# A three-layer interaction network: layer 2 follows layer 1 by five units instead of six

**Trace summary.** One profiled execution on the slowest core, in us unless ns is written; L12 is line 12 of the kernel. 1 busy time (PEld: TensorE's weight loads), 2 busy tenths in 40 slices (PEclk: granted clock), 3 DMA queues, 4 the chain that ended last, 5 costly groups with the idle time before them and its releaser, 6 DMA issues.

```text
span 1215.4 us, 17030 instructions
## 1 busy us (share of the span) xinstructions
PE 1190.5 (98%) x6517; PEld 486.9 (40%) x6517; DVE 1153.9 (95%) x557; ACT 648.9 (53%) x882; POOL 709.1 (58%) x721
## 2 busy tenths in 40 slices
PE   5999999999999999999999999999999999999998
PEld 5433443454434333333333333333333333333365
DVE  5789899998999999999999999999999999999994
ACT  3744354565554666556565555556655555665431
POOL 7757677858767574756657485665747562220202
PEclk7999999999999999999999999999999999999999
DMA  7699999999788787888878788887887987777730
GB/s 166 177 253 238 248 223 239 237 231 227 225 233 221 230 230 230 227 221 238 236 219 228 224 231 232 235 230 217 232 230 228 215 241 229 227 222 214 216 105 1
DMA packets 71226, 264.50 MB, mean 218 GB/s; under 512 B 28869, under 2 KB 37727, under 8 KB 40618
## 3 DMA queue, kind: packets, MB, share of 16 engines
q1 hardware_dynamic: 52632, 255.12, 75.4%
q0 software_dynamic: 15872, 4.09, 3.3%
q10 hardware_dynamic: 2642, 4.20, 1.5%
HBM read 259.14 MB, written 4.20 MB: 217 GB/s over the span
## 4 chain that ended last, share of the span: by engine, by line
PE 71%; POOL 14%; issue 8%; DVE 4%; ACT 1%; DMA 1%; POOLq 0%; ACTq 0%; DVEq 0%
PE accs L1020 53%; POOL emb L408 10%; PE l0w L973 7%; DVE prod L868 4%; PE l0w L933 3%; PE xe L1051 2%; PE xe L1029 2%; DMA emb<-in_tbl,idx 1%; PE l0w L916 1%; PE l0w L967 1%; POOL x3f L467 1%; POOL sq_last L427 1%; POOL zin L447 1%; PE accs L1016 0%; POOL zin L452 0%
## 5 line engine op out<-in xcount | busy, mean ns | idle before, releaser
L1020 PE MATMUL accs<-prod,w2s 128*64 128x512 f32 x2016 | 930.6, 594 | 0.7 <-DVE prod L868 0.5
L1020 PE MATMUL accs<-prod,w1s 128*64 128x512 f32 x2016 | 927.9, 593 | 0.0
L868 DVE TENSOR_TENSOR prod<-kept,xe 128x2048 f32<-128x2048 f32 x256 | 583.7, 2280 | 25.4 <-PE accs L1020 10.6
L868 DVE TENSOR_TENSOR prod<-kept,xp 128x2048 f32<-128x2048 f32 x256 | 582.9, 2278 | 7.2 <-ACT xp L628 7.2
L408 POOL DMA_INDIRECT emb<-in_tbl,idx x496 | 473.4, 954 | 173.8 <-issue 118.1
L1020 PEld LDWEIGHTS accs<-prod,w1s 128*64 128x64 f32 x2016 | 272.4, 137 | 430.3 <-issue 389.1
L1020 PEld LDWEIGHTS accs<-prod,w2s 128*64 128x64 f32 x2016 | 269.5, 137 | 40.7 <-issue 17.9
L603 ACT ACTIVATE sq<-l0w 128x1024 f32<-128x1024 f32 (+1 forms) x128 | 129.5, 1012 | 173.6 <-PE l0w L933 135.7
L973 PE MATMUL l0w<-sq,u 128*64 128x512 f32 x532 | 156.3, 593 | 4.2 <-ACT sq L603 3.8
L467 POOL TENSOR_TENSOR x3f<-x3f 64x512 f32<-64x512 f32 x31 | 39.5, 1276 | 177.9 <-ACT x3f L668 177.8
L651 ACT ACTIVATE xe<-accs 64x512 f32<-64x512 f32 (+1 forms) x130 | 73.1, 562 | 106.9 <-DVE prod L868 105.7
(11 more groups left out here) (122 smaller groups left out, 627.8 us busy)
## 6 DMA issues: line engine op xcount, KB each, us to landing
kept<-x_rows SPq DMA_DIRECT2D x252, 512.0 KB, 4.4
kept<-x_rows SPq DMA_DIRECT2D x450, 256.0 KB, 5.3
emb<-in_tbl,idx POOLq DMA_INDIRECT x496
x_rows<-x3f ACTq DMA_DIRECT2D x31, 128.0 KB
kept<-in_small SPq DMA_DIRECT2D x1, 562.5 KB
kept<-in_small SPq DMA_DIRECT2D x1, 546.9 KB
prod<-in_w_all SPq DMA_DIRECT2D x1, 512.0 KB, 7.0
w1s<-in_w SPq DMA_DIRECT2D x4, 128.0 KB
```

The lines of the kernel that those rows point to most:

```text
L868: nc.vector.tensor_tensor(prod[layer][:, q % BUFS[layer], :, :], kept[:, q % KEPT, :, :], xp[layer][:, :].unsqueeze(1).to_broadcast([128, ...
L1020: last = mm(accs[64 * (layer - 1):64 * layer, s % 2, :], wk[layer][:, t, :], prod[layer][:, q % BUFS[layer], i, :], start=t == 0, stop=t = ...
```

**Starting point.**

- time, median of 3 runs: 1215.66 us (1215.57 to 1217.88)
- time of the profiled execution: 1217.23 us
- its span in the trace: 1215.4 us
- TensorE matmul busy: 1190.5 us (98%)
- VectorE busy: 1153.9 us (95%)
- GpSimd busy: 709.1 us (58%)
- ScalarE busy: 648.9 us (53%)
- TensorE clock granted, mean: 0.993
- DMA: 264.50 MB, mean 218 GB/s
- chain that ended last: PE 71%, POOL 14%, issue 8%, DVE 4%

**Computes.**

```python
e = jnp.stack([tbl_0[ids[:, 0]], ..., tbl_31[ids[:, 31]]], axis=1)   # 2048 x 32 x 16
x0 = xk = e
outs = []
for W in (W0, W1, W2):                       # 64 outputs each
    xk = jax.nn.relu(jnp.einsum('bmd,bhd,mhk->bkd', x0, xk, W))
    outs.append(jnp.sum(xk, axis=2))
z = jnp.concatenate(outs, axis=1)
h = jnp.concatenate([z, dense_ctx], axis=1)
h = jnp.maximum(h @ W_top1 + b_top1, 0.0)
h = jnp.maximum(h @ W_top2 + b_top2, 0.0)
y = h @ W_top3
```

**Patch.** The offset OFF goes from 6 to 5, so the loop has 261 trips instead of 262, and layer 2's products and matmuls of a unit stand one trip earlier. The eviction of x2 of block s, which stood at (4s + 4, 3) for even s and (4s + 5, 0) for odd s, stands at (4s + 4, 0) for both. The second group of copied rows is n % 8 == 5 in place of 4, and the copies stand at other steps. The pieces of the dense network for the last groups move one trip earlier, and GpSimd's halving of the last squares (`halve_last`) comes one trip earlier, ahead of the splits.

```diff
-OFF = 6
+OFF = 5
...
-COPIED = [n for n in range(40, UNITS) if n % 8 in (3, 4)]
-COPY_AT = {(n - 4, 3) if n % 8 == 3 else (n - 3, 0): n for n in COPIED}
+COPIED = [n for n in range(40, UNITS) if n % 8 in (3, 5)]
+COPY_AT = {(n - 3, 3) if n % 8 == 3 else (n - 3, 2): n for n in COPIED}
...
-    LAST_GROUP - 2: [(238, 2), (241, 2), (245, 2), (248, 2), (249, 2), (250, 2), (251, 2), (252, 0), (252, 2)],
-    LAST_GROUP - 1: [(253, 0), (253, 2), (254, 0), (254, 2), (255, 0), (255, 2), (256, 2), (257, 3), (259, 0)],
+    LAST_GROUP - 2: [(238, 0), (240, 2), (244, 2), (247, 2), (248, 2), (249, 2), (250, 2), (251, 0), (251, 2)],
+    LAST_GROUP - 1: [(252, 0), (252, 2), (253, 0), (253, 2), (254, 0), (254, 2), (255, 2), (256, 3), (258, 0)],
...
-        at[(4, 0) if s == 0 else (4 * s + OFF - 2, 3) if s % 2 == 0 else (4 * s + OFF - 1, 0)] = s
+        at[4 * s + OFF - 1, 0] = s
...
+                if n % 8 == 0 and HALVES <= n // 8 + 1 < PAIRS:
+                    halve_last(n // 8 + 1)
                 if 2 <= t < BT and n % 16 == SPLIT_AT[t][0] + 1:
                     split_rest(t)
                 if 2 <= t < BT and n % 16 == SPLIT_AT[t][1] + 1:
                     split_low(t)
-                if n % 8 == 1 and HALVES <= n // 8 + 1 < PAIRS:
-                    halve_last(n // 8 + 1)
...
                     if (n, i) in X2S:
                         take_x2(X2S[n, i])
-                    if i == 0 and (n, i) in COPY_AT:
-                        copy_rows(COPY_AT[n, i])
...
-                    if i == 3 and (n, i) in COPY_AT:
+                    if (n, i) in COPY_AT:
                         copy_rows(COPY_AT[n, i])
```

**Estimate beforehand.** TensorE was taken to set the steady pace, 4.44 us a unit against VectorE's 4.40. Saved trip 3.4 plus earlier x2 1.2, with 0 in the head, made 4.6 us less: 1211.0 us, range 1207.0 to 1215.5.

**After the run.** The edit saved 0.65% of the run time.

The changed kernel takes 1208.51 us (median of 7 runs, 1208.02 to 1213.44) against 1216.03 us before (7 runs on the same chip): ratio 0.9935, interval 0.9914 to 0.9955, 7.5 us less. The forecast was 1211.0 us (1207.0 to 1215.5), faster.

What follows compares the result with a forecast made beforehand.

Steps and rivals of the forecast that it cites:

- The saved trip: Tail, where TensorE sets the pace: one trip less, eight layer-2 records 0.43 us apart, saves 3.4 us.
- the added product: Head: layer-2 product (2.2 us) falls into VectorE's 3.30 us wait for x1 at 68.94 us; layer 1 loses 0.
- Moving x2 ahead of the split of tile 2: At 137.51 us, VectorE's 3.35 us wait for x2: eviction moves from (20, 3) to (20, 0), about 1.2 us back.
- The eviction was to come about 1.2 us late: Each block: x2's eviction waits for TensorE, delaying one product about 1.2 us; two product buffers should hide it from TensorE.
- The other side: VectorE's slack is 0.17 us a block; 0.35 us never made up costs 63 blocks 11 us: 1222 us; slower 0.14.

**Why the prediction was right, and where it was off.**

The main cause of the measured gain (7.5 us, ratio 0.9935) is twofold. One trip of the loop with layer 2 alone is gone from the tail, which is 4.40 us shorter (21.17 to 16.77 us in the traces). And long waits of VectorE for x2 in the first 400 us are gone, because x2 no longer stands behind late work in ScalarE's queue; layer 1 takes 4.95 us less. Two smaller differences between the two traces, a start 1.88 us later and an end 1.38 us shorter, vary from trace to trace whatever the kernel. The forecast, 4.6 us less, was short by 2.9 us; most of that lies in the second half, where 1.2 us was counted. The second half needs no shorter lag: with offset 6 kept and only the halving and one x2 moved ahead, layer 1 became 5.04 us shorter in the trace and the time fell by 3.0 us (ratio 0.9974, 0.9958 to 0.9989). The shorter lag, in turn, pays only with the new order: with the offset alone changed the kernel took 1284.15 us, 5.6% more than before.

- **The saved trip was forecast at 3.4 us, from eight layer-2 records 0.43 us apart; the tail gave 4.40.** The mechanism was right and the term was too small. TensorE in the tail, before and after, from its last layer-1 matmul on:

```profile
1188.65 1.88 PE L1020 MATMUL accs<-prod,w2s 128*64 128x512 f32 x4
1189.95 0.43 PE L1051 MATMUL xe<-h,wt 128*64 128x128 f32 x2
1190.37 1.02 PE L1020 MATMUL accs<-prod,w2s 128*64 128x512 f32 x2
1190.81 0.43 PE L1051 MATMUL xe<-h,wt 128*64 128x128 f32 x2
1191.23 0.59 PE L1020 MATMUL accs<-prod,w2s 128*64 128x512 f32 x1
1191.66 0.60 PE L1051 MATMUL xe<-h,wt 128*64 128x128 f32 x4
1192.09 3.17 PE L1020 MATMUL accs<-prod,w2s 128*64 128x512 f32 x7
...
1195.10 1.02 PE L1020 MATMUL accs<-prod,w2s 128*64 128x512 f32 x2
...
1195.96 0.59 PE L1020 MATMUL accs<-prod,w2s 128*64 128x512 f32 x1
```

```profile
1185.05 2.74 PE L1018 MATMUL accs<-prod,w2s 128*64 128x512 f32 x6
...
1187.63 1.02 PE L1018 MATMUL accs<-prod,w2s 128*64 128x512 f32 x2
...
1188.49 0.59 PE L1018 MATMUL accs<-prod,w2s 128*64 128x512 f32 x1
```

  Before there are 17 records of layer 2 alone, 7.31 us from the first start to the last; after there are nine, 3.44 us. Eight of them at 0.43 us are the 3.44 us of the forecast. The dense-network matmuls (line 1051) at 1189.95 and 1190.81 us leave the spacing at 0.43 us; the four at 1191.66 us hold the next record up by 0.43 us, and no such group stands between the nine. That makes 3.87 us. The last 0.53 us lies ahead of these records: TensorE began its last layer-1 matmul 8.49 us after VectorE began its last layer-1 product before, and 7.96 us after the change. The runs agree: with the dense network's last pieces left in their places the shorter offset gave a tail of 17.36 and 17.56 us, so 3.6 to 3.8 us go with the trip itself, and 0.6 to 0.8 us with the other parts of the change.
- **In the head the added product was to cost layer 1 nothing, since it falls into a wait of 3.30 us for x1.** So it did, within 0.2 us: unit 8 starts 27.08 us after the first product, against 26.89 us.
- **Moving x2 ahead of the split of tile 2 was to give back about 1.2 us.** This term was mis-sized, since it counted only one wait of three. The wait of 3.35 us for x2 at 137.51 us went as forecast (one of 1.65 us for TensorE took its place), but two others, 3.38 us at 302.12 us and 2.54 us at 375.08 us, had the same shape: x2 queued in ScalarE behind a square that waited 4.23 and 5.24 us for GpSimd's halving. Layer 1 became 2.24 us shorter up to unit 40 and 3.97 us from there to unit 88, against the 1.2 us forecast; 1.56 us went back in the steady stretch, which leaves, with 0.30 us won behind it, 4.95 us.
- **The eviction was to come about 1.2 us late once in every block, hidden from TensorE by the product buffers.** The eviction does wait for TensorE now, but the size was too large: VectorE waits 0.36 to 0.80 us, once in two blocks. TensorE is shown busy for 200.00 of 200 us as before, but eight units take 35.79 us (644.21 / 18) instead of 35.70, which is the 1.56 us just named: the buffers hid most of the delay, not all.
- **The other side was put at 1222 us, if 0.35 us of that delay per block were never made up.** This rival was the real risk, and larger than it was made. VectorE has 0.5 us to spare in eight units (35.70 less 35.2), and what its waits for x2 took beyond that was paid in full: 2.0 to 2.4 us of wait in eight units with the offset alone made them 37.40 us; 5.1 us with x2 of the odd blocks put back to the next trip's first step made them 40.47 us (1354.81 us in all). In the changed kernel x2 is ScalarE's first work of the trip and the 1.90 us copies of rows stand behind it, so the wait stays near that slack, 0.5 us on average. With x2 first but the copies, the halving and the last pieces left in place, the kernel took 1225.41 us, slower than before (1.0072, 1.0037 to 1.0106). Which of these three gives how much of that last step was not separated, except the halving, which put back alone changed the time by nothing that could be measured (0.9949, 0.9924 to 0.9974).

The Trainium skill, on the page Perfetto Trace Analysis, section Identifying the Most-Contended Engine, says that matmul busy share is not a good measure of how close TensorE is to its limit, since pipelined instructions look smaller in a trace, and names the share of peak FLOP/s and the summed time of the weight loads over the window instead. The first half agrees with the traces here: from 600 to 800 us TensorE is busy for 200.00 us in the kernel before and in the changed one, though eight units take 35.70 and 35.79 us. On the second, the two sums must be kept apart. The busy time of weight loads in the profile counts overlapping loads once; it rose from 486.9 to 573.1 us while the kernel became faster, since the two layers' loads, which began together before (0.01 us apart at 655 us), now lie one behind the other (0.14 us). The sum that the Trainium skill means did not move for the two layers: 2016 loads for each, 137 ns on average in both kernels.

**What to carry to other kernels.**

Shortening the lag between two stages of a software pipeline moves the hand-over between them nearer to its deadline, so look first at what stands ahead of the hand-over in the queue of the engine that makes it: here 1.9 us of copy and 1.0 us of square ahead of it made the shorter lag cost 5.6%; with the hand-over first it still cost 0.7%, and with the copies and the rest moved too it gained 0.65%. Where two engines are within 1.5% of each other (35.70 against 35.2 us), the slack of the second is the whole budget for any new wait that recurs, and a forecast should set each recurring wait against it. List every wait of the same kind in the trace, not only the first: two more evictions stood behind work that waits for a third engine, and they cost more together (3.38 and 2.54 us) than the one wait that the forecast counted (3.35 us).

**What was not expected of the hardware.**

In the last microseconds the granted TensorE clock differs between traces. The last 6 us before, and the second layer's matmuls of the last group (line 1051 before, 1049 after):

```profile
1209.00:1215.00 6.00, 3.94 (x36) 3.35 (x36) 0.00 (x0) 1.28 (x5) 0.00 (x0) 0.75 0.00 0
...
1209.17 1.98 PE L1051 MATMUL xp<-h,wt 128*64 128x128 f32 x16 [0.28 <-ACT h L689]
```

```profile
1201.71 1.09 PE L1049 MATMUL xp<-h,wt 128*64 128x128 f32 x16 [0.36 <-ACT h L689]
```

Before, the mean granted clock was 0.75 there, so part of the stretch ran at the lower level of 1.2 GHz, after a stretch in which TensorE was busy for 1.84 of 4 us (the like stretch after, 1.95 of 4 us, was followed by no fall); the same 16 records took 1.98 us, against 1.09 us at 1.00 (2.4 GHz) after. From the start of these records to the end of the span it is 6.21 us before and 4.83 us after, the 1.38 us by which the end is shorter. It is no clear effect of the change: in six of the eight traces the granted clock fell near the end, and of the kernels with offset 5, the one with the halving put back also kept 1.00 to the end, and the one with x2 of the even blocks put back fell to 0.72.
